# Value products ahead of transposes, tangents for sigmoids, radial pairs on row halves and small node operations on GpSimd in the first stage of a graph kernel

## What was changed

On TensorE the value products move ahead of the z transposes, the radial weights go from 80 rows to 64 and lie on rows 0 to 63 or 64 to 127, and their order becomes (s, vv0), (vs, next), prev. The sigmoids become tangents of half the argument, with factors of one half and a row of ones in the weights for the remainder. The small operations around the node norms' powers move from VectorE to GpSimd. The gated features lie in one tile, so that the residual is one sum. The radial factors load in four pieces of 64 rows instead of two of 80.

```diff
                     def load_rbf(i, u):
                         cols = bass.ds(i * CHUNK + u * GROUP, GROUP)
-                        sp.dma_start(rbf_rep[u][:], edge_rows[RBF:RBF + 16, cols].unsqueeze(1).broadcast_to([16, 5, GROUP])
-                                     ).then_inc(rbf_in[u], 16)
-                        sp.dma_start(y_rep[u][:], edge_rows[ONE:ONE + 5, cols].unsqueeze(0).broadcast_to([16, 5, GROUP])
-                                     ).then_inc(rbf_in[u], 16)
+                        for low, row in ((0, YX), (64, ONE)):
+                            sp.dma_start(rbf_rep[u][low:low + 64, :], edge_rows[RBF:RBF + 16, cols].unsqueeze(1).broadcast_to([16, 4, GROUP])
+                                         ).then_inc(rbf_in[u], 16)
+                            sp.dma_start(y_rep[u][low:low + 64, :], edge_rows[row:row + 4, cols].unsqueeze(0).broadcast_to([16, 4, GROUP])
+                                         ).then_inc(rbf_in[u], 16)
                     def keep_x(i, u):
...
                     def root_x1(i, n):
                         u, turns = n % 2, 2 * i + n // 2
+                        pool.wait_ge(sn["x1_mv"], new_node(i, n))
+                        wait_old_node(pool, sn["x1_ready"], i, n)
+                        pool.sem_inc(go, 1)
+                        pool.tensor_scalar(nm1[u][:], mv1[u][:, :, 0], -1.0, None, ALU.mult)
+                        pool.tensor_scalar(q1[u][:], mv1[u][:, :, 1], EPS / 4, None, ALU.add).then_inc(sn["x1_q"], 1)
                         pool.wait_ge(sn["x1_q"], new_node(i, n))
                         pool.tensor_tensor(r1[u][:], q1[u][:], half[:, 0:TG], ALU.pow).then_inc(sn["x1_rstd"], 1)
+                        pool.wait_ge(sn["x1_rstd"], new_node(i, n))
+                        pool.tensor_tensor(shift1[u][:], nm1[u][:], r1[u][:], ALU.mult).then_inc(sn["x1_shift"], 1)
                     def root_u(i, n):
                         u, turns = n % 2, 2 * i + n // 2
+                        pool.wait_ge(sn["u_mv"], new_node(i, n))
+                        wait_old_node(pool, sn["out_b"], i, n)
+                        pool.sem_inc(go, 1)
+                        pool.tensor_scalar(nm2[u][:], mv2[u][:, :, 0], -1.0, None, ALU.mult)
+                        pool.tensor_scalar(q2[u][:], mv2[u][:, :, 1], EPS, None, ALU.add).then_inc(sn["u_q"], 1)
                         pool.wait_ge(sn["u_q"], new_node(i, n))
                         pool.tensor_tensor(r2_[u][:], q2[u][:], half[:, 0:TG], ALU.pow).then_inc(sn["u_rstd"], 1)
+                        pool.wait_ge(sn["u_rstd"], new_node(i, n))
+                        pool.tensor_tensor(shift2[u][:], nm2[u][:], r2_[u][:], ALU.mult).then_inc(sn["u_shift"], 1)
...
                             [(W("msg_v_src"), zvs[u][:]), (W("msg_v_dst"), zvd[u][:])], "msgv_ps")
-                        job(i, u, 2, ["r_ready"], [(W("rbf_s"), r80[u][:])], "w_s")
+                        pe.wait_ge(s0["msgs_sb"], new(i, u))
+                        job(i, u, 2, ["r_ready"], [(W("rbf_s"), rad[u][64:128, :])], "w_s")
+                        job(i, u, 0, [], [(W("rbf_vv0"), rad[u][0:64, :])], "w_vv0")
                     def radial(i, u):
-                        job(i, u, 0, ["msgs_sb"], [(W("rbf_vs"), r80[u][:])], "w_vs")
-                        job(i, u, 1, ["msgv_sb"], [(W("rbf_vv1_next"), r80[u][:])], "w_next")
-                        job(i, u, 2, ["p_s"], [(W("rbf_vv1_prev"), r80[u][:])], "w_prev")
-                    def radial_dot(i, u):
-                        job(i, u, 0, ["p_vs"], [(W("rbf_vv0"), r80[u][:])], "w_vv0")
+                        pe.wait_ge(s0["msgv_sb"], new(i, u))
+                        job(i, u, 2, ["p_s"], [(W("rbf_vs"), rad[u][64:128, :])], "w_vs")
+                        job(i, u, 1, [], [(W("rbf_vv1_next"), rad[u][0:64, :])], "w_next")
+                    def radial_last(i, u):
+                        job(i, u, 0, ["p_vv0"], [(W("rbf_vv1_prev"), rad[u][0:64, :])], "w_prev")
                     def attend(i, u):
-                        job(i, u, 2, ["p_prev", "p_vv0"], [(W("av_s"), p_s[u][:]), (W("av_dotv"), p_vv0[u][:])], "av_ps")
+                        job(i, u, 2, ["p_vv0", "p_vs"], [(W("av_s"), p_s[u][:]), (W("av_dotv"), p_vv0[u][:])], "av_ps")
                         job(i, u, 1, ["p_next"], [(W("val_v_sv"), p_s[u][:])], "svy_ps")
                     def value(i, u):
-                        job(i, u, 0, [], [(W("val_v_vs"), p_vs[u][:]), (W("val_v_next"), p_next[u][:]),
+                        job(i, u, 0, ["p_prev"], [(W("val_v_vs"), p_vs[u][:]), (W("val_v_next"), p_next[u][:]),
                                           (W("val_v_prev"), p_prev[u][:])], "valv_ps")
...
                             e = slice(t * P, (t + 1) * P)
-                            pe.matmul(o[:, t, 96:OUT0], m_dot[u][:, e], W("out_dotv"), start=False, stop=False, skip_group_check=True)
+                            pe.matmul(o[:, t, 96:192], m_dot[u][:, e], W("out_dotv"), start=False, stop=False, skip_group_check=True)
                             for m, w in ((m_vs, "out_vs"), (m_next, "out_next"), (m_prev, "out_prev")):
...
                         node(MESSAGE, node_transpose, 0)
+                        at(ATTEND, value)
                         at(MESSAGE, transpose)
-                        at(ATTEND, value)
                         node(MESSAGE, node_product, 0)
...
                         node(MESSAGE, node_product, 1)
-                        at(MESSAGE, radial_dot)
+                        at(MESSAGE, radial_last)
                         at(ATTEND, output)
...
                     def messages(i, u):
                         evict(i, u, "msgs_ps", "p_s", msgs, 0, 128, "msgs_sb", ACT.Identity, bias=msg_bias[:, 0:1])
-                        evict(i, u, "msgv_ps", "p_vv0", msgv, 1, 96, "msgv_sb")
+                        evict(i, u, "msgv_ps", "p_vs", msgv, 1, 96, "msgv_sb")
                     def attended(i, u):
...
                         wait_old(act, s0["h_ps"], i, u)
-                        nc.scalar.activation(m_s[u][64:128, :], E(u, 2)[64:128, :], ACT.Sigmoid).then_inc(s0["sig_sb"], 1)
+                        nc.scalar.activation(m_s[u][64:128, :], E(u, 2)[64:128, :], ACT.Tanh, scale=0.5).then_inc(s0["sig_sb"], 1)
                     def gates_out(i, u):
...
                         act.wait_ge(a_out[u], 16 * i + 16)
-                        nc.scalar.activation(gate[u][0:96, :], E(u, 2)[0:96, :], ACT.Sigmoid).then_inc(s0["gate_sb"], 1)
+                        nc.scalar.activation(gate[u][0:96, :], E(u, 2)[0:96, :], ACT.Tanh, scale=0.5).then_inc(s0["gate_sb"], 1)
                         nc.scalar.activation(gate[u][96:100, :], E(u, 2)[96:100, :], ACT.Copy).then_inc(s0["a_sb"], 1)
...
                             last = nc.scalar.activation(
-                                gates[u][:, 2 * m:2 * m + 2, :],
+                                feats[u][:, 2 * m:2 * m + 2, 0:96],
                                 psum[6 + m][:, 0:2 * MSG].rearrange("p (t f) -> p t f", t=2)[:, :, 0:96], ACT.Silu)
...
-                        dve.wait_ge(rbf_in[u], 32 * i + 32)
-                        wait_old(dve, s0["w_vv0"], i, u)
-                        v.tensor_tensor(r80[u][:], rbf_rep[u][:], y_rep[u][:], ALU.mult).then_inc(s0["r_ready"], 1)
+                        dve.wait_ge(rbf_in[u], 64 * i + 64)
+                        wait_old(dve, s0["w_prev"], i, u)
+                        v.tensor_tensor(rad[u][:], rbf_rep[u][:], y_rep[u][:], ALU.mult).then_inc(s0["r_ready"], 1)
...
                     def products(i, u):
                         product(i, u, msgs, "msgs_sb", 128, 2, "w_s", p_s, "p_s", "svy_ps")
-                        product(i, u, msgv, "msgv_sb", 96, 0, "w_vs", p_vs, "p_vs", "valv_ps")
+                        product(i, u, msgv, "msgv_sb", 96, 0, "w_vv0", p_vv0, "p_vv0", "av_ps")
                     def product_next(i, u):
...
                     def products_left(i, u):
-                        product(i, u, msgv, "msgv_sb", 96, 2, "w_prev", p_prev, "p_prev", "valv_ps")
-                        product(i, u, msgv, "msgv_sb", 96, 0, "w_vv0", p_vv0, "p_vv0", "av_ps")
+                        product(i, u, msgv, "msgv_sb", 96, 2, "w_vs", p_vs, "p_vs", "valv_ps")
+                        product(i, u, msgv, "msgv_sb", 96, 0, "w_prev", p_prev, "p_prev", "valv_ps")
                     def attended(i, u):
...
                         dve.wait_ge(s0["sig_sb"], new(i, u))
-                        v.tensor_tensor(m_s[u][0:64, :], m_s[u][64:128, :], ybc[u][64:128, 0, :], ALU.mult).then_inc(s0["ms_sb"], 1)
+                        v.scalar_tensor_tensor(m_s[u][0:64, :], m_s[u][64:128, :], 1.0, ybc[u][64:128, 0, :], ALU.add, ALU.mult).then_inc(s0["ms_sb"], 1)
                     def gated(i, u):
...
                         dve.wait_ge(s0["gate_sb"], new(i, u))
-                        v.tensor_tensor(valv[u][:], valv[u][:], gate[u][0:96, :], ALU.mult).then_inc(s0["valv_sb"], 1)
```

(86 more changed lines are left out.)

## The computation

```python
# layer 0, for each edge
s_n, v_n = _equiv_layernorm(s, v, gamma_s, beta_s, gamma_v)
msg_s = (s_n @ Ws_src)[src] + (s_n @ Ws_dst)[dst]          # msg_v the same way
w1 = rbf @ W_rbf
m1_s, m1_v = _cg_tp(msg_s, msg_v, y0, y1, w1[:, :CS], ...)
a = (m1_s @ W_alpha).reshape(e, H, AS_)                    # leaky, then softmax over dst
val_s = m1_s @ Ws_val
val_v = jnp.einsum('ecx,cd->edx', m1_v, Wv_val)
val_v = val_v * jax.nn.sigmoid(val_s @ Wg)[..., None]
val_s = jax.nn.sigmoid(val_s)
m2_s, m2_v = _cg_tp(val_s, val_v, y0, y1, w2_ss, ...)
hs = (m2_s @ Ws_vlin).reshape(e, H, AS_)
hv = jnp.einsum('ecx,cd->edx', m2_v, Wv_vlin)
# layer 1, the gates of a node (out_s, out_v: its own weights, and the sum over its edges)
scalars = jax.nn.silu(out_s[:, :MUL0])
gates = jax.nn.silu(out_s[:, MUL0:MUL0 + MUL1])
gated = out_v * gates[:, :, None]
feats = jnp.concatenate([scalars, gated.reshape(n, MUL1 * 3)], axis=1)
return node_features + feats
```

## Where the time went without the edit

| what | value |
|---|---|
| time, median of three | 2606.59 us |
| profiled execution: its own time, its span | 2607.23 us, 2605.4 us |
| mean granted clock of TensorE, as a share | 0.957 |
| TensorE busy | 2258.5 us, 87% |
| VectorE busy | 2087.0 us, 80% |
| ScalarE busy | 1675.8 us, 64% |
| GpSimd busy | 1571.2 us, 60% |
| VectorE's operations on 4 elements around the powers, mean | 158 to 194 ns |
| VectorE's two sums of gated features, mean | 416 and 549 ns |
| six passes of radial products in a row, at 818.58 us | 2.74 us |

### One profiled run, no edit

The page is one execution under the profiler, slowest core; times in us unless marked ns, Lnnn a source line. Parts: engine busy times, 40 slices in busy tenths (PEclk is TensorE's granted clock), DMA queues, the critical chain, the costliest instruction groups (busy, mean ns, idle before and its releaser), DMA issues. The chain is left out here.

```text
span 2605.4 us, 51942 instructions
## 1 busy us (share of the span) xinstructions
PE 2258.5 (87%) x12618; PEld 1621.3 (62%) x12618; DVE 2087.0 (80%) x6508; ACT 1675.8 (64%) x3360; POOL 1571.2 (60%) x1374
## 2 busy tenths in 40 slices
PE   0898998999989989899899189999959999999993
PEld 0565665666655655666556178888856666666662
DVE  1788888898888988888888378888837888888883
ACT  0687787887788877888877156776643444444442
POOL 2565655656556556565564046666654878888884
PEclk9899999999999999999999599999979999999997
DMA  5555655555556555565556156677746566666671
GB/s 153 155 168 155 172 165 153 172 162 170 158 158 175 163 160 163 157 173 165 157 167 137 35 176 217 225 229 232 231 139 175 165 177 184 178 187 192 178 203 47
DMA packets 270565, 438.20 MB, mean 168 GB/s; under 512 B 90850, under 2 KB 106792, under 8 KB 270290
## 3 DMA queue, kind: packets, MB, share of 16 engines
q1 hardware_dynamic: 192818, 299.07, 39.0%
q0 software_dynamic: 48896, 73.00, 11.2%
q10 hardware_dynamic: 28800, 65.55, 7.0%
HBM read 280.26 MB, written 171.76 MB: 173 GB/s over the span
## 5 line engine op out<-in xcount | busy, mean ns | idle before, releaser
L573 POOL TENSOR_TENSOR r<-q,half 128x4 f32<-128x4 f32 x100 | 102.4, 1024 | 372.0 <-DVE q L947 372.0
L547 POOL DMA_INDIRECT xg<-in_x,sidx x208 | 235.6, 1132 | 101.8 <-issue 61.5
L1166 POOL DMA_INDIRECT x<-x1d,tidx x200 | 224.6, 1123 | 91.7 <-issue 70.7
L1507 POOL DMA_INDIRECT out_rows<-od,tidx x200 | 223.9, 1120 | 57.0 <-issue 56.7
L547 POOL DMA_INDIRECT xg<-in_x,didx x208 | 222.2, 1068 | 56.8 <-issue 56.8
L1494 POOL DMA_INDIRECT xg<-x,sidx x200 | 208.5, 1043 | 65.6 <-issue 60.1
L599 PE MATMUL banks<-r,w_sb 80*96 80x512 f32 (+1 forms) x500 | 243.1, 600 | 0.4 <-DVE p_s L813 0.4
L743 ACT ACTIVATE x1n<-xn,shift,r 128x160 f32<-128x160 f32 x400 | 175.4, 509 | 60.7 <-ACT outn L775 32.8
L1636 ACT ACTIVATE agg<-banks 128x192 f32<-128x192 f32 x200 | 66.2, 331 | 189.4 <-PE banks L1586 189.4
L612 PE MATMUL banks<-id_sb,z 128*96 128x128 f32 (+1 forms) x600 | 93.0, 316 | 106.1 <-DVE h_sb L894 53.2
L775 ACT ACTIVATE outn<-un,shift,r 128x160 f32<-128x160 f32 x400 | 174.6, 513 | 0.0
(11 more groups left out here) (234 smaller groups left out, 7277.5 us busy)
## 6 DMA issues: line engine op xcount, KB each, us to landing
ybc<-edge_rows SPq DMA_DIRECT2D x250, 192.0 KB, 5.2
xn<-in_x SPq DMA_DIRECT2D x100, 320.0 KB, 3.8
x<-x1n ACTq DMA_DIRECT2D x100, 320.0 KB, 3.5
out_rows<-outn ACTq DMA_DIRECT2D x100, 320.0 KB, 2.2
ybc<-edge_rows SPq DMA_DIRECT2D x100, 256.0 KB, 4.3
dline<-dst_line SPq DMA_DIRECT2D x100, 256.0 KB
self_rows<-selfo SPq DMA_DIRECT2D x50, 384.0 KB, 2.4
selfo<-self_rows SPq DMA_DIRECT2D x50, 384.0 KB, 5.7
```

The lines of the kernel that those rows point to most:

```text
L547: pool.indirect_dma_start(out=xg[u][:, side * TG + t, :], out_offset=None, in_=x, in_offset=bass.IndirectOffsetOnAxis(ap=idx[:, t:t + 1], ...
L1166: pool.indirect_dma_start(out=x1, in_=x1d[u][:, t, :], in_offset=None, out_offset=bass.IndirectOffsetOnAxis(ap=tidx[u][:, t:t + 1], axis=0 ...
L1507: pool.indirect_dma_start(out=out, in_=od[u][:, t, :], in_offset=None, out_offset=bass.IndirectOffsetOnAxis(ap=tidx[u][:, t:t + 1], axis=0 ...
```

## Timing with the edit

The edit saved 4.2% of the run time.

The changed kernel takes 2498.99 us (median of four, 2491.29 to 2502.9) against 2606.57 us: ratio 0.9584, 95% interval 0.956 to 0.9608, 107.6 us less. The later stages did not move; all of it lies in the first stage.

A forecast was written before the change was run, and what follows sets the result against it. TensorE was taken to bound the first stage: 23.9 us of work without the gap plus 1.1 us of new waits make 25.0 us a group, 2.4 x 50 = 120 us less. Predicted 2490 us, between 2430 and 2590.

The forecast's parts named there:

- The idle time of TensorE ahead of the transposes: First stage, ahead of the z transposes: 106.1 us idle, 2.1 us a group, which the value products moved ahead should fill.
- TensorE falls to 23.9 us of work, and with 1.1 us of new waits the period is 25.0 us: First stage, one group of 512 edges: TensorE still bounds the period, 25.0 us instead of 27.4, 120 us less over 50 groups.
- The radial pairs: Radial products on TensorE, opposite 64-row halves side by side: one pass hidden in each of two pairs, 0.9 us.
- The tangents do remove the loads: ScalarE in the first stage: if tangents share Silu's table, its loads go, 99 of 1283 ns at the gates alone.
- VectorE's saving of 1.5 us a group: VectorE in the first stage: it loses eight small operations and the second sum, about 1.5 us.
- GpSimd as the way to a slower time: GpSimd's twelve added small operations each cost as much as a power: 30.5 us a group, 2760 us; chance of slower 0.13.

## Review

### Why the prediction came out near, and which steps did not hold

The forecast was 2490 us in a range of 2430 to 2590; 2499 us was measured. The total is close, but not all of the sum holds, and part of the agreement is luck.

The main cause of the 107.6 us: a ring between TensorE and VectorE was opened, and VectorE, which then set the pace, was given less to do. Moving the value products ahead of the transposes, alone, gave 62.7 us. The node operations on GpSimd and the single sum, added to that without tangents and without the new radial order, gave another 51.4 us (2543.93 to 2492.58; that kernel also loads the radial factors in four pieces and multiplies them over 128 rows instead of 80). With the node operations alone put back on VectorE the changed kernel lost 49.9 us, so they are nearly all of the second step. The two steps make 114 us, more than the whole change.

- The idle time of TensorE ahead of the transposes, half of it ended by VectorE's h_sb (the output of the group that is closed), was read rightly and could be filled by the value products. It was counted as 2.1 us a group; moved alone, they gave 62.7 us, 1.25 us a group, as VectorE with 24.1 us of work then set the pace. Two things were left out: the granted clock behind that wait (0.51 and 0.67 in two stretches after it), and that filling is not the only way. With the whole rest of the change in place and the value products put back behind the transposes, the transposes wait only 17.7 us between 70 and 1270 us and most groups take the same 24.5 us. Which part makes h_sb ready in time there was not isolated.
- The step that failed is "TensorE falls to 23.9 us of work, and with 1.1 us of new waits the period is 25.0 us". It sums on TensorE, and no row stands behind the 1.1 us. The changed kernel does come near both numbers: in a stretch without falls of the clock (430 to 720 us) TensorE is busy 277.88 of 290 us, 23.5 us a group, and its radial products wait 55.3 us over fifty groups. But VectorE sets the period, and TensorE's waits are only what is left of it, so that agreement is luck. In six kernels with 22.9 to 24.1 us of VectorE work a group the period is that work plus 1.7 to 2.2 us; left out are the kernel before, that with the tangents alone, that with the sigmoids put back, and the changed one, whose period holds the falls of the clock told below. Without pairs and in the old radial order TensorE is busy 287.79 of the same 290 us, 24.3 us a group, and VectorE 270.48 us where the changed kernel has 270.75: the period is 24.52 us in both. With TensorE busy 99% by the records, whose matmul ends are modelled, it looks like the limit there; that it is not rests on these equal periods, and on the 1.35 us that the period grew when VectorE got 1.2 us more to do.
- The radial pairs do run side by side, better than forecast: four passes take 1.06 us to the next start, where four alone took 4 x 430 ns = 1.72 us. That is 0.66 us twice a group where the forecast had 0.9 us in all, but only some 0.2 us a group reach the period (24.75 us with each product over all 128 rows in the same order, 24.52 with the pairs). The page "TensorE: Matmul & The Clock Gate" of the Trainium skill, in its section "Part 3: Packing small matmuls — row/col tiling", states that matmuls on distinct row groups run concurrently; the trace agrees with that, by the 1.06 us.
- The tangents do remove the loads (198 loads at gates and sigmoids before, one at the gates after), which the forecast had made its condition. But their worth depends on the rest: nothing alone (2607.35 us), 19 us with the old radial order in the changed kernel, 101 us in the new one. In the new one TensorE stands at msgs, the messages that ScalarE takes out of their bank, behind the load, 1.8 us a group with sigmoids. So the tangents mostly pay for what the new radial order would cost without them. The page "ScalarE: Activation LUTs" of the Trainium skill, section "What ACT_TABLE_LOAD costs", gives 1283 ns for the load itself; the trace agrees, 1283 ns.
- VectorE's saving of 1.5 us a group was 1.2 us (24.1 to 22.9). It stood beside the sum and not in it, and it was the term that counted: with the eight small operations back on VectorE the kernel took 2548.87 us.
- GpSimd as the way to a slower time did not come about: its small operations take 236 to 389 ns, 3.7 us a group where 4.8 were forecast, and it is busy 410 of 500 us, 20.2 us a group instead of 23.

The new radial order and its pairs made the kernel slower: without them it took 2473.4 us. But most groups are no slower. From the start of the 15th group's message products (zs) to that of the 27th's the changed kernel takes (721.4 - 427.1) / 12 = 24.52 us a group, with the old radial order (710.9 - 416.6) / 12 = 24.52, with the value products put back (712.4 - 418.3) / 12 = 24.51. The difference lies in four groups of the changed kernel's profile, the 14th, 28th, 42nd and 49th: they take 36.3, 28.2, 34.7 and 34.7 us, 133.8 in all, where the same four take 105.7 us with the old radial order and 106.3 us with the value products put back. The profiled executions are 28.5 and 25.5 us apart. In each of the four TensorE waited for p_s, VectorE's first product of the messages, and its clock then fell. Here is the first (windows view; the granted clock is the third number from the end):

```profile
390.00:397.00 7.00, 6.29 (x26) 2.81 (x26) 6.45 (x17) 5.12 (x12) 5.35 (x7) 1.00 0.87 255
397.00:400.00 3.00, 0.83 (x7) 0.61 (x7) 2.78 (x11) 2.95 (x8) 2.77 (x5) 0.94 0.84 250
400.00:410.00 10.00, 10.00 (x35) 6.72 (x34) 9.03 (x17) 4.34 (x11) 8.15 (x9) 0.50 0.45 150
410.00:420.00 10.00, 10.00 (x34) 7.53 (x34) 5.32 (x21) 0.77 (x2) 7.41 (x12) 0.50 0.19 51
420.00:430.00 10.00, 9.90 (x50) 5.92 (x48) 5.31 (x15) 7.18 (x16) 3.47 (x6) 0.99 0.73 202
```

The timeline has VectorE's wait some 11 us before, for node rows that a DMA gathers, and the matmul that ended TensorE's wait:

```profile
388.38 0.69 DVE L841 TENSOR_REDUCE sums<-xg 128x8 f32<-128x512 f32 x1 [1.75 <-DMA xg<-in_x,didx]
...
399.70 2.02 PE L620 MATMUL banks<-rad,w_sb 64*96 64x512 f32 x4 [2.17 <-DVE p_s L836]
```

TensorE works without a break from 400 to 420 us and VectorE starves behind it (5.32 of 10 us in the second half). From 400 to 500 us VectorE started 226 operations where the stretches of 100 us around it have 249 to 258, so the fall cost about 10 us. Ahead of the other three falls it is the same: VectorE waits 1.7 to 2.3 us for gathered rows, and some 11 us later TensorE waits 2.1 to 2.2 us for p_s. With the old radial order, and with the value products put back, VectorE waits for gathered rows in the same four groups, and no such fall follows; in the second of these kernels TensorE then waits 1.5 us for p_s in the first three. Why the rows come late in these groups is not shown. The changed kernel's four executions have a mean granted clock of 0.959 to 0.965 and spread over 12 us, those of the two others 0.966 to 0.972, so such falls were probably in all four; only one was profiled.

### What to carry to other kernels

When two engines wait for each other in a ring, find the engine that has the least idle time once the ring is open, and take the sum on that one; time saved on the other is time it will wait. Try each part of a change alone and undone: a part can be worth nothing alone and 101 us in the whole, because it pays for what another part costs. Compare the time group by group before a difference is put down to the part that was undone: here some 20 us lay in four groups of fifty. An order that lets the matrix engine stop at one early result of a slower engine should be held against the old order again once the rest is in place.

### What was not expected of the hardware

Waits of TensorE of nearly the same length had very different prices. In the changed kernel a wait of 2.17 us for p_s at 399.7 us was followed by a granted clock of 0.50 for some 20 us of unbroken work, the lower of its two levels of 1.2 and 2.4 GHz. The same wait at 754.6 us was followed by 0.51 and 0.74 for only some 4 us. With the value products put back, a wait of 2.08 us at 1263 us was followed by no fall at all. In the kernel before, some of the waits of 2.1 to 2.4 us ahead of the transposes were followed by falls of some 4 us (0.51 and 0.67 from 806.0 to 810.0 us), and one wait of 4.15 us at 100.9 us by 0.50 for 20 us. GpSimd's power on 4 elements took 1173 to 1211 ns among the other small operations, 1022 to 1024 ns before, while plain operations on the same 4 elements took 236 to 389 ns.
